# Twelve expert tiles inside the last iteration of the first phase of a four-layer network kernel

**Profiler page.** How to read it: one execution, slowest core, us unless ns; L and a number is a source line. 1 busy time by engine, 2 the same in 40 slices (tenths; PEclk the granted TensorE clock), 3 DMA queues, 4 the chain that set the end, 5 groups by cost and what they waited for, 6 DMA issues and landing times. The chain is left out here.

```text
span 3104.5 us, 110626 instructions
## 1 busy us (share of the span) xinstructions
PE 2552.6 (82%) x45968; PEld 1877.6 (60%) x45968; DVE 2124.6 (68%) x5114; ACT 1599.9 (52%) x2897; POOL 1104.4 (36%) x1092
## 2 busy tenths in 40 slices
PE   4578888788888888787778999999978888888665
PEld 2355555555556555555567888888866666666443
DVE  4878988899888889888734222222334777768996
ACT  4445555555455555354134555555546656565452
POOL 0000233343333333333305777777743323323000
PEclk8768988888888889888679999999988999999877
DMA  2000122212222112222227999999998676765621
GB/s 65 13 6 10 55 74 72 72 59 72 72 69 75 68 57 74 64 98 92 70 89 234 338 350 340 339 332 331 323 349 290 213 268 215 263 226 166 232 105 27
DMA packets 205413, 486.45 MB, mean 157 GB/s; under 512 B 35570, under 2 KB 85236, under 8 KB 196596
## 3 DMA queue, kind: packets, MB, share of 16 engines
q1 hardware_dynamic: 143476, 322.02, 31.5%
q0 software_dynamic: 52224, 148.97, 12.7%
q10 hardware_dynamic: 9216, 8.39, 0.9%
HBM read 303.82 MB, written 175.42 MB: 154 GB/s over the span
## 5 line engine op out<-in xcount | busy, mean ns | idle before, releaser
L1024 POOL DMA_INDIRECT scr_xs<-xn_r,idx x512 | 526.3, 1028 | 1157.9 <-DMA scr_xs<-xn_r,idx 604.0
L1034 POOL DMA_INDIRECT scr_ys<-y,idx_t x576 | 577.9, 1003 | 617.7 <-issue 333.1
L695 PE MATMUL ps<-xT,wr 128*128 128x256 f32 (+1 forms) x2560 | 568.9, 366 | 31.3 <-issue 16.7
L695 PEld LDWEIGHTS ps<-xT,wr 128*128 128x128 f32 x2560 | 442.1, 194 | 96.3 <-issue 52.6
L1990 DVE TENSOR_TENSOR h<-sg,ps 128x256 f32<-128x256 f32 (+1 forms) x320 | 125.3, 394 | 504.5 <-ACT sg L1288 469.9
L1296 ACT ACTIVATE y<-ps,of_row 128x256 f32<-128x256 f32 x576 | 244.9, 471 | 240.8 <-DMA scr_ys<-y,idx_t 115.8
L703 PE MATMUL ps<-wr,h 128*128 128x256 f32 x1152 | 305.8, 384 | 32.8 <-ACT y L1296 32.7
L511 PE MATMUL ps<-sq,w_proj 128*128 128x512 f32 x512 | 257.7, 642 | 4.3 <-issue 1.6
L703 PEld LDWEIGHTS ps<-wr,h 128*128 128x128 f32 x1152 | 215.2, 192 | 64.8 <-issue 38.1
L1636 DVE TENSOR_TENSOR tu<-tu,tmp 128x60 f32<-128x60 f32 (+14 forms) x480 | 242.7, 506 | 16.5
L1633 DVE TENSOR_TENSOR tmp<-tu 128x60 f32<-128x60 f32 (+14 forms) x480 | 241.6, 503 | 13.4
(11 more groups left out here) (266 smaller groups left out, 4270.5 us busy)
## 6 DMA issues: line engine op xcount, KB each, us to landing
wr<-in_wexp SPq DMA_DIRECT2D x320, 384.0 KB, 4.5
xt<-scr_xs SPq DMA_DIRECT2D x256, 280.0 KB, 4.4
yg<-scr_ys SPq DMA_DIRECT2D x64, 1024.0 KB, 6.8
scr_ys<-y,idx_t POOLq DMA_INDIRECT x576
scr_xs<-zeros SPq DMA_DIRECT2D x64, 140.0 KB
xt<-scr_xs SPq DMA_DIRECT2D x64, 140.0 KB, 4.4
x_in<-in_x SPq DMA_DIRECT2D x64, 128.0 KB, 3.1
x_res<-in_x SPq DMA_DIRECT2D x64, 128.0 KB, 2.8
```

The costliest lines, as they stand in the source:

```text
L695: last = pe.matmul(ps[:, bank, half * TILE:half * TILE + wide], wr[:, t % NW, at:at + EI], xT2[:, t % NH, k, 0:wide], start=k == 0, stop=k ...
L1024: nc.gpsimd.indirect_dma_start(xs[int(i >= FIRST)][:, :], bass.IndirectOffsetOnAxis(idx[:, i % NR, c, k:k + 1], 0), xn_r[:, i % NR, c, :], ...
L1034: nc.gpsimd.indirect_dma_start(ys[int(t >= NTH[0])][:, :], bass.IndirectOffsetOnAxis(idx_t[:, t % NRT, r:r + 1], 0), y2[:, t % NY, r, :], ...
```

**Starting point.**

- kernel before, median of three runs: 3116.64 us
- the profiled execution, its own time: 3106.32 us
- span of the profiled execution: 3104.5 us
- TensorE busy in the span: 2552.6 us (82%)
- VectorE / ScalarE / GpSimd busy: 68% / 52% / 36%
- mean granted TensorE clock: 0.883

**Task.**

```python
def step(S, inp):                      # _L0_attn_ref: 16 heads of 16, one state each
    q_t, k_t, v_t, b_t = inp
    v_new = (v_t - jnp.einsum('bhd,bhdm->bhm', k_t, S)) * b_t[..., None]
    S = S + jnp.einsum('bhd,bhm->bhdm', k_t, v_new)
    o_t = jnp.einsum('bhd,bhdm->bhm', q_t, S)
    return (S, o_t)
...
topk_idx, topk_w = _gate(x, gate_w, gate_bias)          # _L0_ffn_ref
g = jnp.einsum('th,eih->eti', x, expert_gate)
u = jnp.einsum('th,eih->eti', x, expert_up)
outs = jnp.einsum('eti,ehi->eth', jax.nn.silu(g) * u, expert_down)
outs_t = jnp.transpose(outs, (1, 0, 2))
gathered = jnp.take_along_axis(outs_t, topk_idx[:, :, None], axis=1)
final = (gathered * topk_w[:, :, None]).sum(1)
shared = _mlp(residuals, shared_gate, shared_up, shared_down)
return final.reshape(orig_shape) + shared
...
x = x + _L0_attn_ref(_layernorm(x), ...)
x = x + _L0_ffn_ref(_layernorm(x), ...)
x = x + _L1_attn_ref(_layernorm(x), ...)
x = x + _L1_ffn_ref(_layernorm(x), ...)
return x
```

**Change tried.** The last iteration is taken out of the loop on TensorE, ScalarE and VectorE and written out, with slots for twelve tiles between its steps. These tiles use two PSUM banks, 4 (turns and downs) and 5 (ups), which the last iteration's recurrence does not use. The stage in which tiles run alone becomes twelve tiles shorter. The sync queue's loads wait for earlier events, and three first-phase tiles (kne, a_c, tmp) change their place in SBUF. The helpers for tiles move ahead of the loop, unchanged.

```diff
+AMID_BANKS = {"T": (4,), "GU": (5,), "YT": (4,)}
 LAG, LEAD = 3, 2
-EARLY = 16
+AMID = 12
+EARLY = 16 + AMID
...
         beta = sb1("beta", [P, G, N])
+        kne = sb1("kne", [P, 2, G, N])
+        a_c = sb1("a_c", [P, CH, 2 * H])
+        tmp = sb1("tmp", [P, 2 * 240])
         nq = sb1("nq", [P, 2, 2, G, N])
-        kne = sb1("kne", [P, 2, G, N])
...
-            for j in range(-2, NB):
+            for j in range(-2, NB - 1):
...
+            j, p = NB - 1, NB - 2            # TensorE
+            tiles = iter(range(NT + LAG))
+            tile_banks = AMID_BANKS
+            down = shared_down(p - 1)
+            from_state(j, 0)
+            solved(j, 0, down)
+            for _ in down:
+                pass
+            pe.wait_ge(s_apf, CHUNKS)
+            attention(p, 0)
+            attention(p, 1)
+            to_state(j, 0)
+            for t in range(LEAD):
+                turn_tile(t)
+            slots(3)
+            route_turn(p, 1)
+            to_output(j, 0)
+            from_state(j, 1)
+            route_turn(p, 0)
+            slots(1)
+            solved(j, 1)
+            shared_up(p, "SG", 0, 0)
+            to_state(j, 1)
+            shared_up(p, "SU", 1, 0)
+            slots(1)
+            to_output(j, 1)
+            shared_up(p, "SG", 0, 1)
+            from_state(j, 2)
+            logits(p)
+            shared_up(p, "SU", 1, 1)
+            slots(1)
+            solved(j, 2)
+            to_state(j, 2)
+            to_output(j, 2)
+            slots(2)
+            from_state(j, 3)
+            slots(1)
+            solved(j, 3)
+            to_output(j, 3)
+            to_state(j, 3)
+            slots(1)
+            ranks(p)
+            slots(2)
+            tile_banks = TILE_BANKS
+
             p = NB - 1
             pe.wait_ge(s_sev, CHUNKS + 1)
-            pe.wait_ge(s_apf, CHUNKS)
             pe.wait_ge(s_uev, CHUNKS)
             pe.wait_ge(s_oev, CHUNKS)
-            tiles = iter(range(NT + LAG))
             for _ in shared_down(p - 1):
                 pass
-            for t in range(LEAD):
-                turn_tile(t)
             slots(2)
...
-            sp.wait_ge(s_ku, CHUNKS)
-            sp.wait_ge(s_pu, CHUNKS)
-            sp.wait_ge(s_oev, CHUNKS)
-            sp.wait_ge(s_sev, CHUNKS + 1)
+            sp.wait_ge(s_ap, CHUNKS)
+            sp.wait_ge(s_kt, NB)
+            sp.wait_ge(s_bv, NB)
+            sp.wait_ge(s_tt, 2 * NB)
+            sp.wait_ge(s_qs, CHUNKS - NC)
...
+            j, p = NB - 1, NB - 2            # ScalarE
+            tiles = iter(range(NT + LAG))
+            squares(p)
+            inverses(p)
+            new_values(j, 0)
+            for t in range(LEAD):
+                tile_in(t)
+            slots(1)
+            root("route", p)
+            slots(1)
+            route_rows(p)
+            slots(1)
+            new_rows(j, 0)
+            halves("RT", p, xT1, 1)
+            halves("RT", p, xT1, 0)
+            slots(1)
+            new_values(j, 1)
+            gate(p, 0)
+            slots(1)
+            new_rows(j, 1)
+            gate(p, 1)
+            sigmoids(p)
+            slots(1)
+            new_values(j, 2)
+            new_rows(j, 2)
+            slots(3)
+            new_values(j, 3)
+            new_rows(j, 3)
+            slots(3)
+
             p = NB - 1
             squares(p)
             inverses(p)
-            tiles = iter(range(NT + LAG))
-            for t in range(LEAD):
-                tile_in(t)
             slots(2)
...
-            slots(NTH[0] - 6)
+            slots(NTH[0] - AMID - 6)
...
+            j, p = NB - 1, NB - 2            # VectorE
             tiles = iter(range(NT + LAG))
+            right_side(j, 0)
+            head_sums(p)
+            head_norm(p)
             shared_rows(p - 1, 0)
             shared_rows(p - 1, 1)
+            residual(p)
+            new_state(j, 0)
             route_tiles(0)
+            slots(1)
+            route_rows(p)
+            slots(1)
+            weights(p - 1)
+            slots(1)
+            right_side(j, 1)
+            slots(1)
+            new_state(j, 1)
+            gated(p, 0)
+            slots(1)
+            right_side(j, 2)
+            gated(p, 1)
+            slots(1)
+            new_state(j, 2)
+            slots(2)
+            right_side(j, 3)
+            slots(1)
+            choose(p)
+            new_state(j, 3)
+            slots(1)
+            positions(p)
+            slots(2)
+
+            p = NB - 1
+            shared_rows(p - 1, 0)
+            shared_rows(p - 1, 1)
```

More of the change, by code:

```diff
@@ L201, in network_kernel @@
         beta = sb1("beta", [P, G, N])
+        kne = sb1("kne", [P, 2, G, N])
+        a_c = sb1("a_c", [P, CH, 2 * H])
+        tmp = sb1("tmp", [P, 2 * 240])
         nq = sb1("nq", [P, 2, 2, G, N])
-        kne = sb1("kne", [P, 2, G, N])
         kt = sb1("kt", [P, 2, G, B, NC, 2 * HD])
         bv = sb1("bv", [P, 2, G, B, NC, 2 * HD])
-        a_c = sb1("a_c", [P, CH, 2 * H])
         tu = sb1("tu", [P, 2, CH, CH])
-        tmp = sb1("tmp", [P, 2 * 240])
         tt = sb1("tt", [P, 2, CH, 2 * H])
@@ L587, in tables, with turn_tile, up_tile, down_tile @@
                                start=True, stop=True), bank)
-            for j in range(-2, NB):
+            def turn_tile(t):
+                pe.wait_ge(s_xt[t % NX], 16 * (t // NX + 1))
+                bank = into("T", t)
+                for k in range(G):
+                    for r in range(parts(t)):
+                        last = pe.transpose(ps[:, bank, k * TILE + r * P:k * TILE + (r + 1) * P],
+                                            xt[:, t % NX, r, k * P:(k + 1) * P], identity[:])
+                done(last, bank)
+            def up_tile(t):
+                pe.wait_ge(s_wr[t % NW], 16 * (t // NW + 1))
+                ring.emptied(pe, "T", t)
+                bank = into("GU", t)
+                wide = parts(t) * P
+                for half in range(2):
+                    for k in range(G):
+                        at = half * G * EI + k * EI
+                        last = pe.matmul(ps[:, bank, half * TILE:half * TILE + wide], wr[:, t % NW, at:at + EI],
+                                         xT2[:, t % NH, k, 0:wide], start=k == 0, stop=k == G - 1)
+                done(last, bank)
+            def down_tile(t):
+                ring.emptied(pe, "GU", t)
+                bank = into("YT", t)
+                for r in range(parts(t)):
+                    last = pe.matmul(ps[:, bank, r * D:(r + 1) * D], h2[:, t % NH, r * P:(r + 1) * P],
+                                     wr[:, t % NW, 2 * G * EI:], start=True, stop=True)
+                done(last, bank)
+            def slots(n):
+                for _ in range(n):
+                    t = next(tiles, None)
+                    if t is None:
+                        return
+                    if t < NT:
+                        up_tile(t)
+                    if t >= LAG:
+                        down_tile(t - LAG)
+                    if t + LEAD < NT:
+                        turn_tile(t + LEAD)
+            for j in range(-2, NB - 1):
                 on = stages(j, NB)
@@ L676, in _ @@
                     tables(on["H"])
[L678 to L717, removed]
+            j, p = NB - 1, NB - 2
@@ L1196, in _, with tile_in, tile_gate, tile_out @@
             act.wait_ge(s_ready, 1)
-            for j in range(-2, NB):
+            def tile_in(t):
+                if t >= NH:
+                    ring.filled(act, "GU", t - NH)
+                if is_half(t):
+                    bank = ring.filled(act, "T", t)
+                    nc.scalar.activation(xT2[:, t % NH, :, 0:P],
+                                         ps[:, bank, :].rearrange("p (g n) -> p g n", g=G)[:, :, 0:P], ACT.Copy)\
+                        .then_inc(s_xe[bank], 1)
+                else:
+                    empty("T", t, xT2[:, t % NH].rearrange("p g n -> p (g n)"))
+            def tile_gate(t):
+                bank = ring.filled(act, "GU", t)
+                if t >= NH:
+                    ring.emptied(act, "GU", t - NH)
+                wide = parts(t) * P
+                nc.scalar.activation(sg2[:, t % NH, 0:wide], ps[:, bank, 0:wide], ACT.Silu).then_inc(s_2s, 1)
+            def tile_out(t):
+                act.wait_ge(s_route, t // 2 + 1)
+                if t >= NY:
+                    act.wait_ge(s_ys[t % NY], sent_upto(t - NY))
+                bank = ring.filled(act, "YT", t)
+                for r in range(parts(t)):
+                    last = nc.scalar.activation(y2[:, t % NY, r, :], ps[:, bank, r * D:(r + 1) * D], ACT.Copy,
+                                                scale=of_row[:, t % NRT, r, 1:2])
+                last.then_inc(s_xe[bank], 1)
+            def slots(n):
+                for _ in range(n):
+                    t = next(tiles, None)
+                    if t is None:
+                        return
+                    if t < NT:
```

(54 more changed lines are left out.)

**After the run.** Change in run time: +0.5%.

The changed kernel took 3127.96 us (median of 18 runs, 3118.14 to 3133.81), the kernel before in its 18 runs 3112.13 us. The ratio is 1.005, with a 95% interval of 1.0037 to 1.0063: slower by about 16 us. The profiled execution of the changed kernel has a span of 3126.3 us, against 3104.5.

A forecast was written before the change was run, and what follows sets the result against it. The prediction took TensorE to bound both the last iteration and the tile stage. 52 us added, less 14 of filled holes and 36 saved, gave +2, about no change: 3118 us, between 3100 and 3136.

The forecast's parts named there:

- no change: Whole kernel: time within 0.3% of the kernel before, chance 0.38.
- slower: Whole kernel: slower than the kernel before by over 0.3%, chance 0.30.
- TensorE sets the pace on both sides: Last iteration and tile stage: TensorE is busy 43.34 of 62 us before the first tile matmuls, 95% in the tile stage.
- Twelve tiles out of the stage in which tiles run alone: Tile stage: 12 tiles fewer, at 3.0 us each, save 36 us.
- Twelve ups, turns and downs: Last iteration: the added tile matmuls take 34 us at full clock; three downs no longer skipped in the next stage add 3.
- 4 more for low clock: Last iteration: the first three ups fall where the clock is still low, estimated from 0.70, adding 4 us.
- A turn directly behind a down: Shared bank in the last iteration: turn t+2 waits for the eviction of down t-3, about 1.0 us nine times, 9 us.
- Table switches and VectorE's turn: Last iteration: ScalarE switching between route root and gates, and VectorE freeing the only GU bank, together 2 us.
- Holes that tiles fill: Last iteration: tiles fill 14 of TensorE's 18.7 us of idle gaps; those after small matmuls waiting for nothing shown may stay.
- the list of new waits: Last iteration: 9 us for evictions on the shared bank, 2 us for table switches and VectorE freeing a bank.
- fast side: Whole kernel: clock rises at once, evictions hide behind state matmuls, all holes fill, about 3101 us; faster by over 0.3%, chance 0.32.

**Why the prediction was right in its range and wrong in its sum.**

The forecast was 3118 us, within 3100 to 3136, with "no change" as the likeliest case (0.38) and slower at 0.30. The kernel came out at 3128 us, 0.5% slower: inside the range, but the likeliest case was not the one that came. The difference was forecast as +2 us and measured as +15.8. That the time still lies inside is owed to a range of 36 us, and in part to luck: the forecast started from 3116.6 us, the median of three runs of the kernel before, which is 4.5 us above the 3112.1 of its 18 runs.

The main cause: the twelve tiles lengthen the last iteration of the first phase and what follows it, up to the second tile table (the stretch), by 50.1 us and take only 33.2 from the stage in which tiles run alone. TensorE sets the pace in both places, so moving its work gains only what falls into its holes, the gaps in which it was idle. The tiles filled 12 us of them, and 21.4 us of new waits stood against these. Two edits that take away the larger part of these waits, a turn set apart from the down that shares its PSUM bank and the first six loads ahead of a store in the sync queue, brought the kernel from 1.005 to 1.0003 of the time of the kernel before; the same new order of the iteration with no tiles in it took 0.9999. In the profile of the kernel with both edits TensorE waits 11.0 us less in the stretch and is busy 5.9 us less for the same matmuls, at a granted clock of 0.88 instead of 0.86. Part of this goes with the late load: the first up took 3.22 us behind it and 1.89 with the loads ahead. Whether all of the 5.9 us comes from the waits is not shown.

Point by point:

- TensorE sets the pace on both sides, so the work mostly moves and does not vanish: right. In the changed kernel its busy time rises by 39.5 us in the one place and falls by 32.2 in the other (551.55 to 519.36).
- Twelve tiles out of the stage in which tiles run alone save 36 us: 33.2 measured. The forecast used 33 tiles per 100 us from the middle of the stage; this term was 2.8 us too large. In single executions of the four kernels with inner tiles it was between 30.2 and 34.6.
- Twelve ups, turns and downs cost 34 + 3 us and 4 more for low clock, together 41: 39.5 measured, as the rise of TensorE's whole busy time in the stretch. (The 0.9 us from the start of a down to the next matmul stands in none of the forecast's rows; in the changed kernel it is 0.86, from 1723.52 to 1724.38 us.) The 4 us for the clock were not measured alone, and the reason given for them held only in part. The first up took 3.22 us, about that of half clock, the second and third 1.97; later ones fell back, as the one at 1640 us with 3.54 us beside 1.89 at full clock.
- A turn directly behind a down on the PSUM bank that both use waits 1.0 us for the eviction, nine times: right, nine waits and 9.4 us. With the turns set apart six of the nine waits were gone and the kernel was 7.8 us faster by the medians, with intervals that overlap a little; where the first loads stood ahead of the store in both kernels, the turns set apart made 11.8 us. To this the next stage added 2.4 us of downs behind evictions, since its first slots now have downs too; this was not in the sum.
- Table switches and VectorE's turn, 2 us: 2.5 us more measured on the ups, which waited for the eviction of a turn and for VectorE to free their bank; how much of it is the table switches is not shown. ScalarE loaded its tables 11 times in the stretch, 9 times before. A table load took 1.28 us in the trace; the Trainium skill, ScalarE: Activation LUTs, section "What ACT_TABLE_LOAD costs", has about 1283 ns, which agrees.
- Holes that tiles fill, 14 us: 12.0 measured.
- The step that failed is the list of new waits: 9 and 2 us were forecast, 22.3 came, the 9.4, 2.4 and 2.5 of above among them. The largest term left out is the loads. The forecast took the tiles' rows to be there when the first turn wanted them, since the change lets the sync queue wait for earlier events. The loads began only at 1551.25 us, behind the store of block 13 in the same queue, and TensorE waited 4.15 and 1.94 us; all waits for loaded rows together are 6.3 us more than before. With the first six loads ahead of that store both waits went, and the stretch was 5.8 us shorter than in the changed kernel and, where the turns were set apart as well, 7.1 shorter (189.7 to 182.6). These are single executions, and the edit alone is not told apart from the change by its median (1.004 against 1.005, with intervals that overlap).

The sum as it was forecast was 36 saved, 52 added and 14 filled, +2; measured it is 33.2 saved, 39.5 of work, 22.3 of more waits and 12.0 filled, +16.6, beside 15.8 in the medians. Most of the miss is 6.3 us of late loads, 2.4 of downs in the next stage, 2.8 of saving and 2.0 of holes that were too large by estimate, and 1.7 of waits for the new values of the recurrence and for nothing shown.

The forecast's fast side was that the evictions hide behind the state's matmuls and all holes fill, 3101 us. With both edits six of nine evictions did hide, and the time came to 1.0003, not below. What stays open is how far the remaining waits could go: in that kernel TensorE still waited 2.5 us for evictions ahead of turns, 2.4 ahead of downs and 2.6 for VectorE to free the bank of the ups, and 10.3 us for nothing shown; no run took those away.

**What to carry to other kernels.**

Moving work of the engine that sets the pace into an earlier stage gains at most the holes that it fills there; count these from the timeline first, here 12 us, and hold every new wait against them, since nine waits of one microsecond and one late load were most of what turned the change into a loss. Compare the busy time too: of the 16.9 us that mending the two gave back in that stretch, 5.9 were busy time for the same matmuls at a higher clock. When loads are to start earlier, relaxing what they wait for is not enough: see what stands ahead of them in the issuing engine's order. Where two uses share a bank, put other work between them, and not one directly behind the other.

**What the runs showed of the hardware.**

The granted clock fell in the middle of the denser work too, and rows show it. In the changed kernel (windows):

```profile
1560.00:1575.00 15.00, 10.77 (x297) 8.98 (x297) 7.01 (x18) 9.77 (x17) 0.96 (x1) 0.95 0.65 225
...
1600.00:1615.00 15.00, 10.69 (x318) 7.89 (x320) 1.53 (x3) 3.23 (x6) 1.92 (x2) 0.73 0.21 65
```

TensorE was busy for 10.8 and 10.7 us of these two windows, with clocks of 0.95 and 0.73; the same eight up matmuls took 1.89 us at the full level (2.4 GHz) and 3.54 at the lower one (1.2 GHz). In these two windows the clock did not follow the busy share. Groups of 32x32 matmuls had pauses of 0.2 to 2.9 us for nothing that the profile shows, which sum to between 7.6 and 12.4 us in the stretch of the six kernels: 7.6 before and 8.5 in the changed kernel, so the tiles around them did not fill these. No run shows what causes them.
